# Eight of thirteen score blocks as three fp32r products, in a fused cross-attention and expert layer

**Profile.** One profiled execution on the slowest core, in us unless ns is written; L12 is line 12 of the kernel. 1 busy time (PEld: TensorE's weight loads), 2 busy tenths in 40 slices (PEclk: granted clock), 3 DMA queues, 4 the chain that ended last, 5 costly groups with the idle time before them and its releaser, 6 DMA issues.

```text
span 342.9 us, 8815 instructions
## 1 busy us (share of the span) xinstructions
PE 331.4 (97%) x2328; PEld 296.5 (86%) x2329; DVE 255.4 (74%) x774; ACT 198.2 (58%) x512; POOL 172.4 (50%) x310
## 2 busy tenths in 40 slices
PE   7989999999999999999999999999998999999995
PEld 6779899898998999989989999888786888888884
DVE  2686877978889888888798877974685666676456
ACT  3355765866859658677586674666322554555420
POOL 6332042375665755756557435335740566666742
PEclk9999999999999999999999999999999999999999
DMA  6990624617347165172461642300541233322167
GB/s 210 300 302 8 193 54 139 203 53 239 109 132 230 42 203 164 74 237 79 158 209 41 196 125 85 106 8 17 154 79 46 79 88 86 88 81 77 55 230 268
DMA packets 45611, 44.97 MB, mean 131 GB/s; under 512 B 3088, under 2 KB 40096, under 8 KB 45584
## 3 DMA queue, kind: packets, MB, share of 16 engines
q1 hardware_dynamic: 42736, 39.70, 37.6%
q0 software_dynamic: 2272, 4.67, 4.2%
q10 hardware_dynamic: 576, 0.26, 0.4%
HBM read 36.87 MB, written 7.76 MB: 130 GB/s over the span
## 4 chain that ended last, share of the span: by engine, by line
PE 85%; DVE 5%; issue 3%; POOL 2%; DMA 2%; ACT 1%; DVEq 0%; SPq 0%; POOLq 0%; ACTq 0%
PE ps_o L1178 25%; PE ps_s L1142 23%; PE ps_s L1430 5%; PE ps_s L1400 3%; PE ps_s L1401 3%; PE ps_s L1402 3%; PE ps_s L1415 3%; PE ps_q L1133 2%; PE ps_o L1192 2%; PE ps_q L1222 2%; PE ps_q L1155 2%; DMA sorted_x<-xs,row_new 2%; PE ps_s L1246 2%; DVE probs_t_all L796 2%; PE ps_o L1186 1%
## 5 line engine op out<-in xcount | busy, mean ns | idle before, releaser
L1178 PE MATMUL ps_o<-ctx_rows_all,probs_t_all 128*128 128x129 f32 (+1 forms) x832 | 100.3, 274 | 0.0
L1178 PEld LDWEIGHTS ps_o<-ctx_rows_all,probs_t_all 128*128 128x128 f32 (+1 forms) x832 | 98.1, 191 | 1.7
L1142 PE MATMUL ps_s<-q_t,ctx_raw 128*128 128x256 f32 x384 | 95.2, 380 | 0.7 <-DVE probs_t_all L796 0.4
L1142 PEld LDWEIGHTS ps_s<-q_t,ctx_raw 128*128 128x128 f32 x384 | 68.3, 190 | 7.9 <-issue 1.0
L573 ACT ACTIVATE probs_t_all<-probs_t_all 128x512 f32<-128x512 f32 x96 | 59.2, 623 | 2.6 <-DVE probs_t_all L796 2.5
L796 DVE TENSOR_TENSOR probs_t_all<-ps_s,less_max 128x512 f32<-128x512 f32 x96 | 58.7, 677 | 0.0
L530 POOL DMA_INDIRECT token_y<-y_sorted,numbers x39 | 37.7, 967 | 34.6 <-DVE y_sorted L1078 18.2
L482 POOL DMA_INDIRECT sorted_x<-xs,row_new x32 | 32.8, 1025 | 40.5 <-DVE row_new L865 34.7
L766 DVE TENSOR_TENSOR tops<-ps_s,tops 128x512 f32<-128x512 f32 x64 | 43.9, 686 | 3.9 <-PE ps_s L1142 1.6
L584 ACT ACTIVATE spread_max<-ident,neg_max 128x128 fp32r<-128x128 f32 x32 | 11.1, 394 | 35.0 <-DVE neg_max L786 35.0
L728 ACT ACTIVATE ctx_raw<-ps_s 128x256 f32<-128x256 f32 x39 | 14.9, 383 | 28.3 <-PE ps_s L1402 28.3
(11 more groups left out here) (170 smaller groups left out, 650.9 us busy)
## 6 DMA issues: line engine op xcount, KB each, us to landing
ctx_raw<-ctx_t SPq DMA_DIRECT2D x16, 800.5 KB, 6.0
ctx_rows_all<-ctx_n SPq DMA_DIRECT2D x16, 768.0 KB
x_sorted<-sorted_x SPq DMA_DIRECT2D x39, 64.5 KB
w_raw<-expert_gu SPq DMA_DIRECT2D x8, 256.0 KB, 4.4
probs_t_all<-token_y SPq DMA_DIRECT2D x4, 512.0 KB, 5.4
out<-X SPq DMA_DIRECT2D x7, 256.0 KB, 2.8
X<-x SPq DMA_DIRECT2D x1, 1536.0 KB, 10.5
token_y<-y_sorted,numbers POOLq DMA_INDIRECT x39, 2.2
```

The lines of the kernel that those rows point to most:

```text
L1142: last = pe.matmul(ps_s[:, c * T * 128:(c + 1) * T * 128], ctx_raw[par][:, c * 128:(c + 1) * 128], q_t[par][:, :], start=True, stop=True)
L1178: last = pe.matmul(ps_o[:, t * A:(t + 1) * A], probs_t[par][0:n, c, t, :], ctx_rows[par][0:n, c, :], start=(c == 0), stop=(c == KC - 1))
```

**Old kernel.**

| | us |
|---|---|
| median of 3 runs | 343.84 (343.61 to 345.21) |
| the profiled execution | 344.66 |
| its span in the trace | 342.9 |
| TensorE busy in the span | 331.4 |
| VectorE, ScalarE, GpSimd busy | 255.4, 198.2, 172.4 |
| matmuls of the weighting (line 1178), of the score blocks (line 1142) | 100.3, 95.2 |
| TensorE's granted clock | 0.998 of full speed |

**Task.**

```python
x = x + tanh(g_xattn[0]) * attention(ctx, ctx, layernorm(x), Wk, Wv, bv, Wq, bq, Wo, bo)
#   scores = einsum('bqd,bkd->bqk', qp, kp) * scale; probs = softmax(scores)
#   einsum('bqk,bkd->bqd', probs, vp), then Wo, bo
x = x + tanh(g_ffn[0]) * ffn(layernorm(x), router_w, expert_gate, ...)
```

**Patch.** From the fourth batch on (`FROM = 3`), the first eight blocks (`SPLIT = 8`) of the scores are computed as high times high, high times low and low times high in fp32r. ScalarE writes the high part of context (in two pieces of 512 columns) and query, GpSimd the low part of the context, VectorE the low part of the query. The query copy of ScalarE stands ahead of two exponentials instead of one, the turning of the maximum stands behind five weighting steps instead of eight, and the spreading product stands behind the first tile's thirteen steps instead of four steps later. The context's load is issued ahead of the rows of the batch before.

```diff
             def load_context(b, par):
...
                 sp.dma_start(ctx_raw[par][:, 0:NK], ctx_t[b]).then_inc(ctx_t_in[par], 16)
+                if type(b) is not int or b > 2:
+                    load_rows_next(b - 1, 1 - par)
+            def load_rows_next(b, par):
                 wait(sp, "pv_done", b - 1)
...
+            def split_context_low(b, par, h):           # GpSimd
+                cols = slice(h * PIECE * 128, (h + 1) * PIECE * 128)
+                wait(pool, "ctx_hi_ready", 2 * (b - FROM) + h + 1)
+                settle(pool)
+                pool.tensor_tensor(ctx_lo[:, cols], ctx_raw[par][:, cols], ctx_hi[:, cols].bitcast(F32),
+                                   ALU.subtract).then_inc(S["ctx_lo_ready"], 1)
...
+            def keep_query_hi(b, par):                  # ScalarE
+                wait(act, "q_ready", b + 1)
+                wait(act, "scores_done", PARTS * (b - 1) + SPLIT // 2)
+                act.activation(q_hi[:, :], q_t[par][:, :], ACT.Copy).then_inc(S["q_hi_ready"], 1)
+            def split_context_high(b, half, par, h):
...
+                act.activation(ctx_hi[:, cols], ctx_raw[par][:, cols], ACT.Copy).then_inc(S["ctx_hi_ready"], 1)
...
                 if has(-3):
                     keep_xn2(b - 3)
+                if in_parts(b + 1):
+                    split_context_high(b + 1, half + par, 1 - par, 0)
                 if has(-2):
                     divide_o(b - 2)
                 if has(-1):
                     exponential(b - 1, 1 - par, 2)
                 if has(-2):
                     keep_o(b - 2)
-                if has(-1):
-                    exponential(b - 1, 1 - par, 3)
+                if in_parts(b + 1):
+                    split_context_high(b + 1, half + par, 1 - par, 1)
                 if has(1):
                     keep_xn_t(b + 1)
                 if has(-1):
-                    exponential(b - 1, 1 - par, 4)
+                    exponential(b - 1, 1 - par, 3)
                 if has(-3):
                     exp_top(b - 3, 1 - par)
                 if has(1):
                     keep_query(b + 1, 1 - par)
+                if in_parts(b + 1):
+                    keep_query_hi(b + 1, 1 - par)
                 if has(-1):
+                    exponential(b - 1, 1 - par, 4)
                     exponential(b - 1, 1 - par, 5)
...
+            def keep_query_lo(b, par):                  # VectorE, behind choose(b - 3)
...
+                dve.tensor_tensor(q_lo[:, :], q_t[par][:, :], q_hi[:, :].bitcast(F32), ALU.subtract).then_inc(S["q_lo_ready"], 1)
...
+                if c < SPLIT and in_parts(b):
+                    if c == PIECE:
+                        wait(pe, "ctx_lo_ready", 2 * (b - FROM) + 2)
+                    pe.matmul(block, ctx_hi[:, cols], q_hi[:, :], start=True, stop=False)
+                    pe.matmul(block, ctx_hi[:, cols], q_lo[:, :], start=False, stop=False)
+                    last = pe.matmul(block, ctx_lo[:, cols], q_hi[:, :], start=False, stop=True)
+                else:
+                    last = pe.matmul(block, ctx_raw[par][:, cols], q_t[par][:, :], start=True, stop=True)
...
-                    weigh(b - 1, earlier, 1 - par, 0, range(0, 8))
+                    weigh(b - 1, earlier, 1 - par, 0, range(0, 5))
                 if has(0):
                     turn_max(b)
...
-                    weigh(b - 1, earlier, 1 - par, 0, range(8, KC))
-                    weigh(b - 1, earlier, 1 - par, 1, range(0, 4))
+                    weigh(b - 1, earlier, 1 - par, 0, range(5, KC))
                 if has(0):
                     spread(b)
...
+                if in_parts(b + 1):
+                    wait(pe, "q_lo_ready", b - FROM + 2)
+                    wait(pe, "ctx_lo_ready", 2 * (b - FROM) + 3)
                 if has(-1):
-                    weigh(b - 1, earlier, 1 - par, 1, range(4, KC))
+                    weigh(b - 1, earlier, 1 - par, 1, range(0, KC))
```

More of the change, by code:

```diff
@@ L27, in flamingo_layer @@
     PARTS = PAIRS + 1
+    SPLIT = 8
+    PIECE = SPLIT // 2
+    FROM = 3
     STEPS = PAIRS + 2
@@ L74, in flamingo_layer @@
         y_token = probs_t_all[:, 0:NT * D].rearrange("p (n d) -> p n d", d=D)
+        ctx_hi = sb("ctx_hi", [128, SPLIT * 128], F32R)
+        ctx_lo = sb("ctx_lo", [128, SPLIT * 128], F32R)
+        q_hi = sb("q_hi", [128, T * 128], F32R)
+        q_lo = sb("q_lo", [128, T * 128], F32R)
         q_t = [sb(f"q_t{i}", [128, T * 128]) for i in range(2)]
@@ L185, in flamingo_layer @@
                  "scores_done tops_kept max_step max_turned neg_max_ready diag_ready spread_done less_max_ready less_done exp_done "
-                 "stats_part stats_ready veps_ready rstd_ready shift_part shift_ready xn_ready xt_done xt_ready "
+                 "stats_part stats_ready veps_ready rstd_ready shift_part shift_ready xn_ready xt_done xt_ready ctx_hi_ready ctx_lo_ready q_hi_ready q_lo_ready "
                  "query_done q_ready pv_done o_ready o_turned o_t_ready proj_done "
@@ L236, in starting, with in_parts @@
             return type(b) is int and b == 0
+        def in_parts(b):
+            return type(b) is not int or FROM <= b < B
         def splits(b):
@@ L314, in _ @@
                 load_context(b, b % 2)
+            load_rows_next(B - 1, 1)
             sp.wait_ge(S["pv_done"], B)
@@ L491, in step @@
                     keep_xn2_lo(b - 3)
+                if in_parts(b + 1):
+                    split_context_low(b + 1, 1 - par, 0)
                 if has(-4):
                     scatter(b - 4, par)
+                if in_parts(b + 1):
+                    split_context_low(b + 1, 1 - par, 1)
                 if type(b) is int and b == 1:
@@ L550, in keep_query @@
                 act.activation(q_t[par][:, :], ps_small, ACT.Identity, bias=c_qk[:, 0:1]).then_inc(S["q_ready"], 1)
+            def keep_query_hi(b, par):
[3 more added lines that the diff above has]
+            def split_context_high(b, half, par, h):
+                cols = slice(h * PIECE * 128, (h + 1) * PIECE * 128)
+                wait(act, ctx_t_in[par], 16 * half + 16)
+                wait(act, "scores_done", PARTS * (b - 1) + (h + 1) * PIECE // 2)
+                settle(act)
+                act.activation(ctx_hi[:, cols], ctx_raw[par][:, cols], ACT.Copy).then_inc(S["ctx_hi_ready"], 1)
             def normalize(b, par):
@@ L787, in negated_max @@
                                   negate=True).then_inc(S["neg_max_ready"], 1)
+            def keep_query_lo(b, par):
+                wait(dve, "q_ready", b + 1)
+                wait(dve, "q_hi_ready", b - FROM + 1)
+                wait(dve, "scores_done", PARTS * (b - 1) + SPLIT // 2)
+                settle(dve)
+                dve.tensor_tensor(q_lo[:, :], q_t[par][:, :], q_hi[:, :].bitcast(F32), ALU.subtract).then_inc(S["q_lo_ready"], 1)
             def less_last(b, par):
@@ L903, in step @@
                     dve.wait_ge(S["ld_x_rest"], 16)
+                if in_parts(b + 1):
+                    keep_query_lo(b + 1, 1 - par)
                 if has(3):
@@ L1135, in scores @@
             def scores(b, half, par, c):
-                if c == 0:
+                if c == (SPLIT if in_parts(b) else 0):
                     wait(pe, ctx_t_in[par], 16 * half + 16)
@@ L1141, in scores @@
                     wait(pe, "less_done", PARTS * (b - 1) + c // 2 + 2)
-                last = pe.matmul(ps_s[:, c * T * 128:(c + 1) * T * 128], ctx_raw[par][:, c * 128:(c + 1) * 128], q_t[par][:, :],
-                                 start=True, stop=True)
+                block = ps_s[:, c * T * 128:(c + 1) * T * 128]
+                cols = slice(c * 128, (c + 1) * 128)
+                if c < SPLIT and in_parts(b):
[6 more added lines that the diff above has]
+                    last = pe.matmul(block, ctx_raw[par][:, cols], q_t[par][:, :], start=True, stop=True)
                 if c % 2 == 1:
```

**Forecast.** TensorE was taken as the bound, busy all 13.85 us per batch; waits of 0.65 + 0.35 + 0.25 = 1.25 us against 0.85 saved gave +0.4 per batch, half to all over twelve batches 2.5 to 5: 347.3 us, range 341.0 to 351.0.

**Effect.** Change in run time: +3.0%.

The kernel after takes 354.48 us (median of 4 runs, 353.89 to 355.12) against 343.73 us for the kernel before in the same session: a ratio of 1.030, 95% interval 1.028 to 1.033, so slower by about 10.7 us. The profiled execution took 354.9 us, its span is 352.7 us, and TensorE's granted clock is 1.0.

What follows compares the result with a forecast made beforehand.

Steps and rivals of the forecast that it cites:

- The saving: Attention scores on TensorE: three fp32r products at 0.32 to 0.36 us replace 0.43 us float32, eight blocks saving 0.6 to 0.85 us per batch.
- The division behind a context copy: ScalarE's division, behind a 0.62 us copy: TensorE, arriving early, waits some 0.65 us per batch for its result.
- The turned maximum behind five weighting steps: Weighting on TensorE: five steps last 1.1 us, so the turn behind them waits 0.3 to 0.4 us per batch.
- The low part of the query: Second tile's weighting waits 0.2 to 0.3 us more per batch for it, behind VectorE's negated maximum and routing.
- GpSimd's two subtractions: Added work on GpSimd per batch, said to fit its idle time; no wait was put in the sum for them.
- The counter-scenario: Exponentials start almost 1 us sooner, waits under 0.4 us, about 338 us; faster by over 0.5% had chance 0.2.

**Why the prediction was wrong.**

It forecast slower, and for the right kind of reason, but at 347.3 us (341 to 351) where 354.5 us were measured: +0.4 us per batch where it is +1.05 (14.90 against 13.85 us). The measured slowdown has one main cause: TensorE stands about 1.06 us per batch for the query's low part, 0.79 us of it because GpSimd's work holds a small VectorE operation ahead of that low part.

**The saving: at the low end of what was said.** It was said that a float32 block costs 0.43 us and three fp32r products 0.32 to 0.36, so that eight blocks save 0.6 to 0.85 us, of which 0.85 was put into the sum. In the kernel after, the loads of three products follow each other every 0.35 to 0.36 us (166.18, 166.52, 166.88 us in the timeline), so the saving is 0.6 us and the sum had 0.25 us too much of it.

**The division behind a context copy: the wait is there, smaller than said.** TensorE was to wait 0.65 us for ScalarE's division, since a copy of the context now stands ahead of it; the weight loads stand 0.28 us there, and the whole scores part shrank only from 7.61 to 7.41 us, so 0.4 of the 0.6 us saved is lost inside it. With the low part awaited later and the division put ahead of the copy, that wait was gone and a later one for VectorE's routing took 0.46 us.

**The turned maximum behind five weighting steps: right in kind, about 0.1 us less than said.** Forecast 0.3 to 0.4 us. With all scores in float32 and only the new order kept, the turn came 0.37 us after its five steps, where it had come 0.13 us after its eight steps in the kernel before. So the order adds some 0.24 us; a batch took 14.05 us instead of 13.85, and the kernel 347.46 us beside 344.72 for the kernel before (ratio 1.007).

**The low part of the query: the step that failed.** TensorE now waits for the query's low part, which stands on VectorE behind the negated maximum and the routing, ahead of the second tile's weighting. The prediction said "0.2 to 0.3 more"; it is 1.06 us (the second tile's weighting loads 1.17 us after the spreading product, against 0.11 without the wait). This is the main cause of the slowdown: with nothing but this wait moved to the head of the scores that read the low part, the kernel took 347.38 us, ratio 1.007 instead of 1.030. What it had left out is a hold. One of VectorE's operations ahead of the low part, the multiplication of 16 columns in the routing, took 0.14 us before and takes 0.93 us after. It reads two operands from SBUF, and GpSimd, which had been idle at that moment, now ends its context subtraction there and then runs the bias addition, which comes later than before; the multiplication ends 0.05 us after that addition. With those two GpSimd operations put later and nothing else changed it took 0.14 us again, the delay behind the spread fell from 1.17 to 0.38 us and the ratio to 1.016. The 0.27 us that were left over the bare 0.11 (0.36 in every second batch) are about the size that was forecast: the term was right without the hold, and the hold of 0.79 us was put at nothing. The prediction had counted GpSimd's two subtractions as work that would "fit its idle time": right for GpSimd, but the time was not free for VectorE.

The Trainium skill, "SBUF — State Buffer", section "SBUF: two separate sides", says that VectorE and GpSimd share one port pair as an exclusive lock, taken by a VectorE operation with two SBUF inputs against a GpSimd operation that reads SBUF, and that the loser "fully blocks". By that rule, the traces agree for the context subtraction and the bias addition: a held VectorE operation ended 0.01 to 0.13 us after one of the two (the 16-column multiplication took 0.93 us to the end of the addition, 0.44 us to the end of the subtraction in an early batch, 0.46 and 0.56 us across part of the addition alone, 0.14 us beside none), and an operation that reads PSUM ran at its usual time beside the same subtraction (the reduction of the turned maximum, 0.42 us with and without). They do not agree for the power of two elements, which GpSimd also reads from SBUF in 0.72 us: the subtraction for the query's low part began 0.15 us behind its start and took 0.43 us, hardly more than the 0.39 us that it took in a batch without one.

**The counter-scenario** (the earlier spread lets the exponentials start sooner, so the waits vanish) didn't come about. With the wait moved out of the way, the subtraction of the maximum began 2.26 us after the load of the spreading product, and it stopped TensorE 0.23 us in every second batch. With the two GpSimd operations later and the multiplication not held, it began 1.47 us after that load (160.09 against 158.62), so 0.79 us of its lateness is the same hold.

**The sum as measured**, per batch: 1.06 for the low part, plus about 0.2 for the rest of the weighting part (the turn, net of the delay that it had before), minus 0.6 for the products, plus 0.4 of waits in the scores: 1.06 + 0.2 - 0.6 + 0.4 = 1.06 us, and about ten batches' worth of that is the 10.7 us. What remains open is how much the split is worth once no operation is held: no run had both the late wait and GpSimd's work out of VectorE's way. With the late wait alone the split kernel (347.38 us) equals the unsplit one in the same order (347.46 us): so far its saving is eaten whole.

**What to carry to other kernels.**

Idle time of an engine is free only for that engine: before giving GpSimd more two-input work, look in the timeline at which short VectorE operations with two SBUF inputs will now start inside it or inside the GpSimd work behind it, and whether something on the critical path stands behind them. A wait belongs at the instruction that reads the data; one that stands ahead of independent work turns each delay of the producer into idle time. And where the bound engine is never idle, shortening its instructions brings only what its suppliers can follow: each wait that was removed here (low part, division) came back in part at the next supplier.

**What the runs showed of the hardware.**

- A VectorE operation of 8 or 16 columns with two inputs in SBUF (0.14 to 0.15 us alone) took up to 1.28 us (1.09 in the row shown) when it started inside a GpSimd operation of 256 or 512 columns with two inputs, and ended with it. Started in the last 0.13 us of such an operation with no other behind it, it took 0.14 to 0.15 us as alone. Started about 0.2 us before the end of one with a second close behind, it ended with the second (0.93 us); started 0.36 us before the end, it ended with the first (0.44 us). Started 0.01 us ahead of one, in one batch, it took 0.14 us. What decides at the change from one GpSimd operation to the next stays open.
- GpSimd's power of two elements took 0.72 us in the kernel after, where VectorE's subtraction for the query's low part began behind it and took 0.43 us (0.39 in a batch without one), and 0.91 to 0.99 us in three batches of the run with both GpSimd operations later, where that subtraction began just ahead of it. So a tiny GpSimd operation held next to nothing, and the hold may go the other way; that was not tested by itself.
- Three fp32r products of 256 columns took 0.35 to 0.36 us against 0.43 for one float32 product: a saving of a sixth, for 24 records instead of 16 in eight blocks, with as long a weight load (0.19 us) for each.
- The profile put 7.9 us of the main wait under "issue" on the weight loads and only 1.8 under `q_lo`, while the matmul rows of the same instructions name `q_lo`: the two kinds of row are to be read together.
